# Projection parts ahead of the first tile of maxima, and the next input normalised in halves

**Profile.** The page is one execution under the profiler, slowest core; times in us unless marked ns, Lnnn a source line. Parts: engine busy times, 40 slices in busy tenths (PEclk is TensorE's granted clock), DMA queues, the critical chain, the costliest instruction groups (busy, mean ns, idle before and its releaser), DMA issues.

```text
span 3463.0 us, 100951 instructions
## 1 busy us (share of the span) xinstructions
PE 3304.4 (95%) x40720; PEld 2028.0 (59%) x40720; DVE 2273.3 (66%) x3988; ACT 2775.6 (80%) x4101; POOL 2572.0 (74%) x2236
## 2 busy tenths in 40 slices
PE   3899999999999999999999999999999999999997
PEld 2555566566566566565566566566566566566564
DVE  7676675766666676675766666676675766665552
ACT  4688878888888888878888788888888888788785
POOL 5477777777777777777777777777777777777775
PEclk7999999999999999999999999999999999999999
DMA  3487877878787887887877788787877877887784
GB/s 106 97 152 132 162 142 158 160 142 166 144 156 153 147 160 146 161 146 157 158 147 158 149 157 152 148 160 145 162 148 150 163 148 158 147 143 143 145 144 111
DMA packets 1342929, 512.91 MB, mean 148 GB/s; under 512 B 1242368, under 2 KB 1291520, under 8 KB 1342464
## 3 DMA queue, kind: packets, MB, share of 16 engines
q1 hardware_dynamic: 1342464, 506.45, 76.2%
HBM read 69.74 MB, written 33.55 MB: 30 GB/s over the span
## 4 chain that ended last, share of the span: by engine, by line
PE 85%; DVE 10%; issue 2%; ACT 1%; POOL 1%; SPq 0%; DMA 0%; DVEq 0%; ACTq 0%; POOLq 0%
PE G L451 17%; PE F L530 12%; PE G L579 9%; PE G L481 8%; PE M L493 7%; PE O L536 7%; PE O L538 6%; PE O L537 6%; PE S L510 6%; PE S L511 6%; DVE mx L960 2%; DVE fmx L950 1%; DVE xh L924 1%; DVE yb L1005 1%; DVE bnst L863 1%
## 5 line engine op out<-in xcount | busy, mean ns | idle before, releaser
L1270 POOL TENSOR_TENSOR flo<-f,fhi 128x512 f16<-128x512 f32 x1024 | 1185.6, 1179 | 492.9 <-ACT f L770 490.1
L1263 POOL TENSOR_TENSOR plo<-p,phi 128x512 f16<-128x512 f32 x1024 | 1211.1, 1183 | 335.1 <-ACT p L759 333.9
L950 DVE TENSOR_REDUCE fmx<-F 128x1 f32<-128x1024 f32 x512 | 625.5, 1222 | 620.1 <-PE F L530 619.3
L960 DVE TENSOR_REDUCE mx<-M 128x1 f32<-128x512 f32 x1016 | 698.6, 688 | 385.2 <-PE M L493 383.9
L759 ACT ACTIVATE phi<-S 128x512 f16<-128x512 f32 x1024 | 621.3, 607 | 342.7 <-PE S L511 342.5
L451 PE MATMUL G<-xh,wT 128*128 128x512 f16 x3072 | 749.7, 381 | 5.4 <-DVE xh L924 5.4
L759 ACT ACTIVATE p<-S 128x512 f32<-128x512 f32 x1024 | 623.7, 609 | 0.0
L768 ACT ACTIVATE fhi<-F,fbias 128x1024 f16<-128x1024 f32 x512 | 572.6, 1118 | 28.5 <-DVE fbias L952 28.3
L770 ACT ACTIVATE f<-F,fbias 128x1024 f32<-128x1024 f32 x512 | 576.2, 1125 | 0.0
L530 PE MATMUL F<-qk 128*128 128x512 f16 x2048 | 526.4, 380 | 6.6 <-ACT f L770 6.4
L536 PE MATMUL O<-vb,phi 128*128 128x65 f16 x4096 | 477.1, 194 | 6.9 <-POOL plo L1263 6.3
(11 more groups left out here) (113 smaller groups left out, 5429.9 us busy)
## 6 DMA issues: line engine op xcount, KB each, us to landing
xin<-in_x_dram SPq DMA_DIRECT2D x64, 512.0 KB, 4.2
qk<-qkhi SPq DMA_DIRECT2D x256, 128.0 KB, 3.0
qk<-qkhi SPq DMA_DIRECT2D x512, 64.0 KB, 2.1
yb<-in_x_dram SPq DMA_DIRECT2D x60, 512.0 KB, 3.7
out_dram<-yb SPq DMA_DIRECT2D x60, 512.0 KB, 2.9
qk<-qklo SPq DMA_DIRECT2D x128, 128.0 KB, 2.8
qk<-qklo SPq DMA_DIRECT2D x256, 64.0 KB, 2.2
fhiT<-fhi SPq DMA_TRANSPOSE x512, 3.2
```

Of the source, the lines that this page charges most:

```text
L950: nc.vector.tensor_reduce(fmx[:, n % 2:n % 2 + 1], F[:, :], AX.X, ALU.max, negate=True).then_inc(f_max, 1)
L960: nc.vector.reduce_max(mx2[:, t, half:half + 1], bank[:, :], AX.X).then_inc(reduced, 1)
L1263: nc.gpsimd.tensor_tensor(plo[:, s % 2, :], p32[:, s % 2, :], phi[:, s % 2, :], ALU.subtract).then_inc(plo_done, 1)
L1270: lo = nc.gpsimd.tensor_tensor(flo[:, n % 2, cols], f32[:, cols], fhi[:, n % 2, cols], ALU.subtract)
```

**Old kernel.**

| | before |
|---|---|
| time, median of 3 | 3467.61 us |
| the profiled execution's own time | 3464.76 us |
| its span | 3463.0 us |
| TensorE (PE) busy | 3304.4 us, 95% |
| VectorE (DVE) busy | 2273.3 us, 66% |
| ScalarE (ACT) busy | 2775.6 us, 80% |
| GpSimd (POOL) busy | 2572.0 us, 74% |
| chain of waits: share of TensorE, of VectorE | 85%, 10% |
| mean granted clock of TensorE | 0.99 |

**Task.**

```python
x_norm = group_norm32(x, gamma, beta)            # 32 groups
qkv = jnp.einsum('oc,bchw->bohw', w_qkv, x_norm) + b_qkv[None, :, None, None]
q, k, v = jnp.split(qkv, 3, axis=1)              # each to (b, 8, 64, 1024)
...
attn = jnp.einsum('bhdn,bhdm->bhnm', q, k) * scale
attn = jax.nn.softmax(attn, axis=-1)
out = jnp.einsum('bhnm,bhdm->bhdn', attn, v).reshape(b, c, h, w)
proj = jnp.einsum('oc,bchw->bohw', w_proj, out) + b_proj[None, :, None, None]
return x + proj
```

**Change tried.** Some projection parts stand ahead of the first tile of maxima in odd steps (V_LEAD, Y_LEAD), and others are in other steps. The first parts of the next but one pair's queries and keys begin in step 13 instead of 14. The input is normalised in halves of 512 columns, in other steps than before, and the steps of the statistics move; the matmuls of the group mean and of the variance are two steps apart instead of one. The amount of arithmetic is the same.

```diff
--- before.py
+++ after.py
@@ -211,10 +211,14 @@
-        QK_PARTS = {14: ((0, 0),), 15: ((0, 1), (0, 2)), 0: ((1, 0),), 1: ((1, 1), (1, 2)),
-                    2: ((2, 0),), 3: ((2, 1), (2, 2)), 4: ((3, 0),), 5: ((3, 1), (3, 2))}
+        QK_PARTS = {13: ((0, 0),), 14: ((0, 1),), 15: ((0, 2), (1, 0)), 0: ((1, 1),), 1: ((1, 2), (2, 0)),
+                    2: ((2, 1),), 3: ((2, 2),), 4: ((3, 0),), 5: ((3, 1), (3, 2))}
+        QK_NEXT = 13
         QK_EVAC = {0: 0, 2: 1, 4: 2, 6: 3}
-        V_PARTS = {5: range(0, 2), 6: range(2, 6), 7: range(6, 8), 9: range(8, 10), 10: range(10, 13), 11: range(13, 16)}
+        V_LEAD = {7: (6,)}
+        V_PARTS = {5: (0, 1), 6: (2, 3, 4, 5), 7: (7,), 9: (8, 9, 10), 10: (11, 12), 11: (13, 14, 15)}
+        V_LEAD_FIRST = {7: (6,), 11: (12,)}
+        V_PARTS_FIRST = {**V_PARTS, 10: (11,)}
         V_EVAC = {8: 0, 12: 1}
         MAX_TILES = {t: (2 * (t - 7), 2 * (t - 7) + 1) for t in range(7, 15)}
@@ -227,20 +231,25 @@
         OT_AT = (7, 8)
-        Y_PARTS = {7: ((0, 0),), 8: ((0, 1),), 9: ((0, 2),), 12: ((1, 0),), 13: ((1, 1), (1, 2))}
+        Y_LEAD = {9: ((0, 2),), 11: ((1, 0),), 13: ((1, 2),)}
+        Y_PARTS = {7: ((0, 0),), 8: ((0, 1),), 12: ((1, 1),)}
         Y_END = {10: 0, 14: 1}
-        Y_PARTS_FIRST = {7: ((0, 0),), 8: ((0, 1),), 11: ((0, 2),), 13: ((1, 0), (1, 1), (1, 2))}
-        Y_END_FIRST = {12: 0, 14: 1}
+        Y_LEAD_FIRST = {9: ((0, 1),), 13: ((1, 2),)}
+        Y_PARTS_FIRST = {8: ((0, 0),), 10: ((0, 2),), 12: ((1, 0), (1, 1))}
+        Y_END_FIRST = {11: 0, 14: 1}
         RES_LOAD_AT, STORE_AT = 1, 15
-        XS_AT = ((0, 9), (1, 5), (1, 11), (2, 5))
-        X_HI_AT = ((0, 10), (1, 8), (1, 12), (2, 8))
-        X_LO_AT = (((0, 13), (0, 15)), ((1, 9), (1, 10)), ((1, 13), (1, 15)), ((2, 9), (2, 11)))
-        STATS_AT = ((1, 3), (2, 3), (2, 7), (2, 15))
-        CHANNEL_AT, MEAN_AT = (2, 15), (3, 1)
-        RSTD_AT = ((3, 5), (3, 5), (3, 7), (3, 9), (3, 9))
+
+        XS_AT = (((0, 5), (0, 5)), ((1, 5), (1, 5)), ((1, 12), (1, 14)), ((2, 5), (2, 5)))
+        X_HI_AT = ((0, 7), (1, 7), (1, 15), (2, 7))
+        X_LO_AT = (((1, 0), (1, 1)), ((1, 8), (1, 10)), ((2, 0), (2, 1)), ((2, 8), (2, 10)))
+        STATS_AT = ((1, 3), (2, 3), (2, 6), (3, 1))
+        CHANNEL_AT, MEAN_AT = (3, 1), (3, 2)
+        RSTD_AT = ((3, 7), (3, 7), (3, 8), (3, 10), (3, 10))
+
+        XS_FIRST, X_HI_FIRST, X_LO_FIRST = (((0, 9), (0, 9)), *XS_AT[1:]), ((0, 10), *X_HI_AT[1:]), (((0, 13), (0, 15)), *X_LO_AT[1:])
         FIRST_STATS_AT = ((0, 1), (0, 1), (0, 3), (0, 3))
         FIRST_CHANNEL_AT, FIRST_MEAN_AT = (0, 3), (0, 3)
         FIRST_RSTD_AT = ((0, 7),) * 5
@@ -258,6 +267,9 @@
         def bank_of(group):
             return G[group % 2]
+
+        def xs_at(b):
+            return XS_AT if b else XS_FIRST
         def behind(pos, steps):
             return pos[0], pos[1] + steps
@@ -317,7 +329,7 @@
             def load_x(b, t):
-                wait(sp, xs_done, CT * (b - 1) + t + 1)
+                wait(sp, xs_done, HALVES * (CT * (b - 1) + t + 1))
                 sp.dma_start(xin[:, t, :], x_d[b, t]).then_inc(x_loaded[t], 16)
             def transpose_outputs(pair, part):
@@ -415,8 +427,9 @@
                     load_residual(b - 1, p, yb[:, :])
                 if t == STORE_AT and b > 0:
                     store(b - 1, p, yb[:, :])
-                if (p, t - 1) in XS_AT and b + 2 < BATCH:
-                    load_x(b + 2, XS_AT.index((p, t - 1)))
+                for i in range(CT):
+                    if (p, t) == behind(xs_at(b)[i][1], 1) and b + 2 < BATCH:
+                        load_x(b + 2, i)
             for part in range(2):
                 transpose_outputs(ALL_PAIRS - 1, part)
@@ -635,6 +648,29 @@
             wait(pe, v_ready, 2)
             for part in range(3):
                 queries_keys(1, 0, part)
+            queries_keys(1, 1, 0)
+
+            def next_values(g, t, parts):
+                for part in parts:
+                    if part == 0:
+
+                        wait(pe, qk_lo, 4 * (g + 1) + 3)
+                    elif part == NT:
+                        wait(pe, v_ready, 2 * (g + 1) + 1)
+                    project_v(g + 1, part, G[0])
+
+            def last_projection(g, b, p, parts):
+                for half, part in parts:
+                    if half == part == 0:
+
+                        wait(pe, qk_lo, 4 * (g + 1) + 4 if g + 1 < ALL_PAIRS else 0)
+                        wait(pe, y_evac, 2 * CT * (b - 1) + 2 * p)
+                        wait(pe, ot_placed, OT_PLACED * (PAIRS * b - 1))
+                    elif part == 0:
+                        wait(pe, y_evac, 2 * CT * (b - 1) + 2 * p + 1)
+                    elif half == 0 and part == 2:
+                        wait(pe, ot_placed, OT_PLACED * PAIRS * b)
+                    project_out(b - 1, 2 * p + half, part, G[1])
             for g, b, p, t, s, n in steps():
                 has_next, next_but_one = g + 1 < ALL_PAIRS, g + 2 < ALL_PAIRS
@@ -646,6 +682,10 @@
                     scores(s)
                 if t % 2 == 0 and in_units(n - TURNED):
                     unit_values(n - TURNED)
+                if has_next:
+                    next_values(g, t, (V_LEAD if p else V_LEAD_FIRST).get(t, ()))
+                if 0 < b < BATCH:
+                    last_projection(g, b, p, (Y_LEAD if p else Y_LEAD_FIRST).get(t, ()))
                 tiles = MAX_TILES.get(t, ()) if has_next else ()
                 for i in tiles[:1]:
                     if i == 0:
@@ -658,32 +698,16 @@
                                 wait(pe, var_read, nb + 1)
                     max_tile(g + 1, i, M)
-                if t < 14 and has_next:
+                if t < QK_NEXT and has_next:
                     for group, part in QK_PARTS.get(t, ()):
                         queries_keys(g + 1, group, part)
-                if t >= 14 and next_but_one:
+                if t >= QK_NEXT and next_but_one:
                     for group, part in QK_PARTS[t]:
                         queries_keys(g + 2, group, part)
                 if has_next:
-                    for part in V_PARTS.get(t, ()):
-                        if part == 0:
-
-                            wait(pe, qk_lo, 4 * (g + 1) + 3)
-                        elif part == NT:
-                            wait(pe, v_ready, 2 * (g + 1) + 1)
-                        project_v(g + 1, part, G[0])
+                    next_values(g, t, (V_PARTS if p else V_PARTS_FIRST).get(t, ()))
                 if 0 < b < BATCH:
-                    for half, part in (Y_PARTS if p else Y_PARTS_FIRST).get(t, ()):
-                        if half == part == 0:
-
-                            wait(pe, qk_lo, 4 * (g + 1) + 4 if has_next else 0)
-                            wait(pe, y_evac, 2 * CT * (b - 1) + 2 * p)
-                            wait(pe, ot_placed, OT_PLACED * (PAIRS * b - 1))
-                        elif part == 0:
-                            wait(pe, y_evac, 2 * CT * (b - 1) + 2 * p + 1)
-                        elif half == 0 and part == 2:
-                            wait(pe, ot_placed, OT_PLACED * PAIRS * b)
-                        project_out(b - 1, 2 * p + half, part, G[1])
+                    last_projection(g, b, p, (Y_PARTS if p else Y_PARTS_FIRST).get(t, ()))
                 for i in tiles[1:]:
                     max_tile(g + 1, i, M)
                 if t == MX_TR_AT and has_next:
@@ -693,7 +717,7 @@
                         wait(pe, mx_copied, g + 1)
                         mean_matmul(nb, gn_ps)
-                    if (p, t) == behind(mean_at, 1):
+                    if (p, t) == behind(mean_at, 2):
                         var_matmul(nb, gn_ps)
             for i in range(2 * CT):
@@ -748,7 +772,7 @@
                 nc.scalar.copy(onh[:, 0, tiles, :], on[:, :, :]).then_inc(on_hi, 1)
             def x_hi(b, t):
-                wait(act, xs_done, CT * b + t + 1)
+                wait(act, xs_done, HALVES * (CT * b + t + 1))
                 nc.scalar.copy(xh[:, b % 2, 0, t, :], xs_of(b, t)[:, :]).then_inc(xhi_done, 1)
             def exponentials(s):
@@ -833,8 +857,9 @@
                     evac_v(g + 1, V_EVAC[t], G[0])
                 if t in ON_HI and in_pairs(g - (t < PREVIOUS)):
                     outputs_hi(g - (t < PREVIOUS), ON_HI[t])
-                if (p, t) in X_HI_AT and b + 1 < BATCH:
-                    x_hi(b + 1, X_HI_AT.index((p, t)))
+                x_hi_at = X_HI_AT if b else X_HI_FIRST
+                if (p, t) in x_hi_at and b + 1 < BATCH:
+                    x_hi(b + 1, x_hi_at.index((p, t)))
                 if in_steps(s):
                     exponentials(s)
                 if t % 2 == 0 and in_units(n):
@@ -912,10 +937,11 @@
                     nc.vector.tensor_copy(gn[:, SQ, :], gn[:, RSTD, :]).then_inc(gn_link, 1)
                     gn_wait(nb, 8)
-            def normalise(b, t):
+            def normalise(b, t, half):
```

(19 more changed lines are left out.)

**Outcome.** The kernel needs nearly the same time, 0.38% more.

The change made the kernel slightly slower: 3480.95 us (median of 12 runs, 3472.61 to 3488.88) against 3466.57 us (12 runs, 3462.3 to 3469.26), a ratio of 1.0038 with a 95% interval of 1.0028 to 1.0049. The forecast was 3420 us.

What follows compares the result with a forecast made beforehand. TensorE was taken to bound the loop, busy 3304.4 of 3463.0 us; 38 us of hidden and 36 us of visible waits removed, less 26 us given back, made 48 us off: 3420 us, range 3385 to 3458.

Steps and rivals of the forecast that it cites:

- The waits of the maxima: Maxima tiles waiting for VectorE's reduction, both using bank M: 38 us of hidden and 36 us of visible waits removed.
- What is given back: Between the two tiles of a step: about 0.3 us open in step 10, 0.12 us in step 13; 26 us lost.
- The net gain of the order: Whole loop: 38 us hidden plus 36 us visible waits won, 26 us given back, 48 us off.
- the forecast's 0.6 less 0.42: Per pair: 0.2 us won in each of steps 9, 11 and 13, less 0.42 us given back in steps 10 and 13.
- The first batch: Counted like all others in the hidden waits: 0.2 us x 3 steps x 63 pairs = 38 us removed.
- a term that was put at nothing: TensorE in the loop: the change adds or removes no work on it; no wait for the projection's data was counted.
- The rival that was named: Second tile waits instead; G1's step 15 refill holds TensorE: 0.3 us more per pair, about 3487 us; slower has chance 0.11.
- its other half: Rival's claim on a step's two tiles: the second one waits as long as the first did before.

**Why the prediction was wrong.**

The kernel was expected to become 48 us faster, at 3420 us, and became 14.4 us slower. The main cause of the outcome: in the first pair of each batch, the third part of the output projection now reads the last pair's transposed outputs in step 10 instead of step 11, while the change delays the DMA transposes that bring them. They stand in the one queue of SyncE, behind an input load that the change put ahead of them and behind issues of 1.2 to 2.5 us. TensorE's wait for them rose from 6.4 us in 2 times to 46.8 us in 16; in every run with the read in step 10, it began, in the mean, within 0.1 us of the landing. The first pairs lost some 38 us, more than the 29 us that the later pairs gained. Issuing the two transposes at the head of their steps and that load five steps later, with every matmul where the change puts it, brought the wait down to 12.4 us and the kernel from 3480.95 us to 3433.72 us, 1% faster than before.

- **The waits of the maxima.** It was said that tiles of maxima wait for VectorE's reduction of the tile before, 54.9 us visibly and about 0.2 us in each of three steps of 63 pairs hidden, and that leading parts remove these. Right in the mechanism: the visible waits fell to 30.0 us, by 25 us where 36 were expected (13 us less in the first pairs of batches 1 to 15, 16 us less in their later pairs, 4 us more in the first batch), and with all leads put behind the first tile (the first pair's projection at its old steps in both) the kernel went from 3454.2 us to 3529.1 us.
- **What is given back.** It was said that step 10, with two value parts between its tiles, leaves 0.3 us open. In the later pairs it took 2.91 us after, against 2.95 us before, though it has six matmuls (0.33 us) less: 0.29 us are given back, as said.
- **The net gain of the order.** 74 us won and 26 us given back, 48 us net, were expected. The later pairs of batches 1 to 15 (all but the first pair of each) gained some 29 us. Their small terms came as forecast: less the moved matmuls, steps 9, 11 and 13 gained 0.18, 0.20 and 0.09 us and step 10 lost 0.29, together 0.18 us a pair, which is also what the forecast's 0.6 less 0.42 gives. The rest is visible waits: for the reductions 17.2 us before and 1.6 after, and for VectorE's last work on a pair's maxima (`mxp`), which in step 15 of the third pair stood behind the statistics, 6.3 us before and 0.6 after, a gain that was not foreseen. No run separates what the leads and what the moved operations on the input did for these.
- **The first batch.** The forecast counted 0.2 us in three steps of all 63 pairs. The first batch has no batch before it to project, and so none of the leads of steps 9, 11 and 13 but one of values; its waits for the reductions rose from 16.8 to 20.6 us.
- **The step that failed: a term that was put at nothing.** The sum was made of waits for VectorE alone, as "the change adds or removes no work", and had no term for the moved output projection waiting for its data. That term measured 40.4 us of waits, and about 15 us more through the clock. The prediction asked what the moved parts do to the banks, and not what they read and when that lands. The first pair's third part moved from step 11 to step 10, and the program names its wait for the transposed outputs. Before the change, the second of the two transposes was issued 6.1 us after step 8's scores began and landed at 10.0 us; the read in step 11 began at 11.0 us. Step 10's scores began at 6.15 us, so a read 1.7 us behind them is due at 7.9 us, and in the changed kernel, where step 9 is longer, at 8.6 us. The trace before would have shown that this is too early.
- **The rival that was named was not the one.** The prediction feared bank G1, refilled in step 15 while VectorE's addition of step 14 is pending. Step 15 took 3.64 us before and after in three of the four pairs, and 3.64 us against 4.14 in the third; no wait for the bank shows. Of its other half, that the second tile of a step waits instead of the first, step 10 shows 0.29 us.
- **Position and delay act together.** With nothing but the first pair's parts moved in the kernel before, the wait was 22.9 us and the time 3469.66 us, ratio 1.0005 (0.9996 to 1.0014): the new steps give back elsewhere what the early read costs, as the first pairs' waits for the reductions fell from 20.9 to 2.9 us. In the changed kernel the transpose goes out 1.65 us later relative to the steps than before the change, and the wait is 46.8 us. The load ahead of it makes 0.94 us of this; what makes the rest was not separated. Issuing the load later alone gave 18.0 us back, the transposes first alone 28.9 us, both 47.2 us.
- **The clock made the wait dearer.** Step 10 of the first pairs took 3.8 us more, of which about 2.7 us (40.4 us over 15 batches) is idle time. About 0.7 us is TensorE at half its clock, described below. The other 0.4 us come with other work: where the clock stayed full, step 10 took 3.32 us less its wait, against 2.95, as it has four matmuls of 512 columns in place of twelve of 128.
- Left open: the first batch took 4.7 us more after the change. 3.8 us more of waits for the reductions and 3.4 us at half clock, which cost 1.7 us, are in it. With only the first pair's output parts moved, which leaves the first batch as it was, it took 3.9 us more too, and there 6.8 us at half clock cost 3.4 us. Why the clock fell there and not in the trace before is not shown.

**What to carry to other kernels.**

When work moves one step earlier, list what it reads and compare the landing of that with the new start, in the trace of the kernel before; here the slack was 1.0 us, and one DMA issue took 1.1 to 2.5 us of the queue. SyncE's queue works in an order of its own: a load that isn't urgent, put ahead, delays every transfer behind it (here by 0.94 us, worth 18.0 us in the kernel). A wait on a shared bank is well filled by putting independent work ahead of the instruction that waits, and its worth depends on how late the other engine is in the new order: without the leads, the later pairs took 1.7 us more each, where the order before had shown 0.2 us in each of three steps.

**What the runs showed of the hardware.**

**A short wait of TensorE can cost more than itself.** In the changed kernel, a matmul of 512 columns that starts 1.0 us after the end of a wait of 2.47 us takes 0.63 us instead of 0.38, and two behind it start 0.41 us apart instead of 0.22 (357.21 and 357.62 us). The window of that stretch (busy time of each engine, granted clock, DMA share, GB/s):

```profile
356.00:358.00 2.00, 2.00 (x16) 1.11 (x15) 0.69 (x1) 0.75 (x1) 0.84 (x1) 0.50 1.05 197
```

The granted clock fell to 0.50, which is 1.2 GHz instead of 2.4, about when TensorE was working again. Between 300 and 3300 us the trace of the changed kernel has nine such stretches, 34.1 us in all, each beginning within 1 us of the end of a wait for the transposed outputs. The kernel before has none, and neither has the one with the two transposes at the head of their steps and the load later. The length of the wait alone does not decide it: the nine waits were 1.92 to 3.46 us long, and those of the other six batches 1.79 to 3.35. Less the wait, steps 10 to 12 of the first pair took 12.10 us in these nine batches and 10.43 in the other six, 1.66 us a batch and 15 us in all. This also makes the changed kernel's times scatter more (3472.61 to 3488.88 us against 3462.3 to 3469.26): the mean granted clock was 0.987 in the fastest of its twelve runs and 0.982 in the slowest. The Trainium skill, on its page "TensorE: Matmul & The Clock Gate", section "Terms", puts the penalty at the throttled time times the share of the clock that is missing, here 34.1 x 0.5 = 17 us; the trace agrees roughly, with 15 us, as some of the stretches begin while TensorE still waits. Its section "HAM oscillation — how this bites in real kernels" describes the same course, a DMA wait in each round that sends the engine back to the lower clock. The waits of its example are some 3 to 5 us and do so every time; here waits from 1.92 us on did it, in nine of fifteen batches, and the measurement decides.

**The issue of a DMA is not small beside the DMA.** A transpose of 128 x 1024 elements takes SyncE's queue 1.34 us and lands 3.39 us after its issue begins; four copies into `qk` take the queue 2.51 us. The Trainium skill, "DMA: Bandwidth & Descriptors", section "Issuing engines are not separate DMA queues", calls the sequencer's time to initiate a DMA usually small relative to the DMA itself. Here the issue is 40% of the time to landing, and with the queue back to back from 342.43 to 353 us the issues decide when the data land. Here the measurement counts: with the transposes at the head of their steps, and nothing else changed, the kernel took 28.9 us less.
